# First attention of four: another order of PSUM banks for the key and relative-position blocks

## The diff under test

Only the table of banks of the first attention is changed. K goes through banks 0, 2, 0, 1 instead of staying in bank 2, and G through 1, 2, 1, 2, 1, 1, 1, 2 instead of 1 and 0 in turn. No operation is added, removed or moved in the order of its engine.

```diff
     Layer(0, 64, C, WIDE,
           {(0, 0): "Q", (0, 1): "V", (1, 1): "TV", (2, 0): "WV", (2, 1): "G", (3, 0): "G", (4, 0): "GK", (4, 1): "G",
            (5, 0): "GK", (5, 1): "G", (6, 0): "K", (6, 1): "G", (7, 0): "G", (7, 1): "K"},
-          {"K": [2], "V": [1, 2, 0], "Q": [0], "T": [0], "W": [1], "G": [1, 0]}, {...}),
+          {"K": [0, 2, 0, 1], "V": [1, 2, 0], "Q": [0], "T": [0], "W": [1], "G": [1, 2, 1, 2, 1, 1, 1, 2]}, {...}),
```

## What the kernel has to compute

```python
q = jnp.einsum('bqh,hnd->bqnd', content_stream, Wq)
k = jnp.einsum('bch,hnd->bcnd', context, Wk)
v = jnp.einsum('bch,hnd->bcnd', context, Wv)
r = jnp.einsum('brh,hnd->brnd', position_encoding, Wr)
ac = jnp.einsum('bqnd,bcnd->bnqc', q + content_bias, k)
bd = _rel_shift(jnp.einsum('bqnd,brnd->bnqr', q + position_bias, r), k.shape[1])
ef = jnp.einsum('bqnd,snd->bnqs', q + segment_bias, segment_encoding)
ef = jnp.where(segment_matrix[:, None], ef[..., 1:], ef[..., :1])
scores = (ac + bd + ef) / jnp.sqrt(jnp.float32(D))
scores = scores - NEG * content_mask
probs = jax.nn.softmax(scores, axis=-1)
attn = jnp.einsum('bnqc,bcnd->bqnd', probs, v)
attn_out = jnp.einsum('bqnd,hnd->bqh', attn, Wo)
```

## Baseline

| | |
|---|---|
| median of 3 runs | 5708.93 us (5705.79 to 5712.2) |
| the profiled execution, its own time | 5710.66 us |
| span of the profile | 5708.9 us |
| TensorE matmuls, share of the span | 5092.9 us, 89% |
| VectorE | 3661.9 us, 64% |
| ScalarE | 3281.0 us, 57% |
| GpSimd | 1177.2 us, 21% |
| mean granted TensorE clock | 0.966 |
| VectorE emptying G (L589) | x512, mean 689 ns |
| mask addition on GpSimd (L927) | x128, mean 3015 ns |

### One profiled run, no edit

The page is one execution under the profiler, slowest core; times in us unless marked ns, Lnnn a source line. Parts: engine busy times, 40 slices in busy tenths (PEclk is TensorE's granted clock), DMA queues, the critical chain, the costliest instruction groups (busy, mean ns, idle before and its releaser), DMA issues. The chain is left out here.

```text
span 5708.9 us, 130027 instructions
## 1 busy us (share of the span) xinstructions
PE 5092.9 (89%) x38469; PEld 4719.6 (83%) x38469; DVE 3661.9 (64%) x10398; ACT 3281.0 (57%) x9219; POOL 1177.2 (21%) x836
## 2 busy tenths in 40 slices
PE   2899999999999876999997979999997989999999
PEld 1788888888888776888886869999997978899988
DVE  3666666666666565566666657787876655555555
ACT  3566666666666544444444447777775346666665
POOL 0333333333333200222221012222221000000000
PEclk9999999999999988999998979999998999999999
DMA  4333333333333321212212122222221111111111
GB/s 141 105 103 105 103 105 103 105 103 105 103 105 103 97 75 38 64 49 51 51 50 56 47 83 74 72 75 73 74 76 51 36 42 44 42 43 42 41 43 32
DMA packets 335184, 414.72 MB, mean 73 GB/s; under 512 B 109398, under 2 KB 318544, under 8 KB 335056
## 3 DMA queue, kind: packets, MB, share of 16 engines
q1 hardware_dynamic: 335056, 413.09, 25.9%
HBM read 234.25 MB, written 127.56 MB: 63 GB/s over the span
## 5 line engine op out<-in xcount | busy, mean ns | idle before, releaser
L464 PE MATMUL a_ps<-a_values,a_probsT 121*100 121x64 f32 (+2 forms) x10240 | 1183.1, 245 | 95.0 <-DVE a_probsT L665 75.0
L464 PEld LDWEIGHTS a_ps<-a_values,a_probsT 121*100 121x100 f32 (+1 forms) x10240 | 1099.7, 169 | 188.8 <-DVE a_probsT L665 107.3
L769 ACT ACTIVATE a_scores<-a_scores,a_expbias 100x361 f32<-100x361 f32 (+1 forms) x2048 | 1115.2, 546 | 178.6 <-DVE a_expbias L658 95.8
L449 PE MATMUL a_ps<-w_ident,a_scores 100*121 100x100 f32 (+1 forms) x5120 | 860.1, 266 | 6.2 <-ACT a_scores L769 3.4
L449 PEld LDWEIGHTS a_ps<-w_ident,a_scores 100*121 100x121 f32 (+1 forms) x5120 | 779.1, 186 | 36.4 <-ACT a_scores L769 20.2
L644 DVE CUSTOM_DVE_ANT_0 a_scores<-a_ps,a_mask 100x361 f32<-100x361 f32 x1024 | 543.5, 531 | 250.7 <-PE a_ps L433 201.3
L942 POOL TENSOR_TENSOR a_src_lo<-a_src,a_src_hi 128x724 fp32r<-128x724 f32 (+1 forms) x128 | 193.3, 1510 | 1996.9 <-ACT a_src_hi L874 1996.8
L880 ACT COPY a_probsT<-a_ps 121x300 f32<-121x300 f32 (+1 forms) x1024 | 374.1, 365 | 389.3 <-PE a_ps L449 385.1
L927 POOL TENSOR_TENSOR a_scores<-a_scores,w_cmask 100x1444 f32<-100x1444 f32 x128 | 385.9, 3015 | 946.1 <-DMA a_scores<-relpos_skew 944.5
L665 DVE COPY a_probsT<-a_ps 121x300 f32<-121x300 f32 (+1 forms) x1024 | 422.4, 412 | 222.8 <-PE a_ps L449 222.5
L310 PE MATMUL a_ps<-a_src_hi,w_wk_hi 128*128 128x362 f32 x896 | 333.2, 372 | 161.0 <-DVE a_kstack L595 137.8
(11 more groups left out here) (251 smaller groups left out, 12395.2 us busy)
## 6 DMA issues: line engine op xcount, KB each, us to landing
relpos_skew<-a_relpos SPq DMA_DIRECT2D x128, 718.8 KB
a_scores<-relpos_skew SPq DMA_DIRECT2D x128, 564.1 KB
a_src<-in_ctxT SPq DMA_DIRECT2D x96, 361.0 KB, 3.2
a_rope_swapped<-a_rope_raw SPq DMA_DIRECT2D x512, 50.0 KB
a_ctx_v<-in_ctxT SPq DMA_DIRECT2D x64, 361.0 KB, 3.1
a_rope_kswapped<-a_rope_kraw SPq DMA_DIRECT2D x256, 50.0 KB
a_rope_kswapped<-a_rope_kraw SPq DMA_DIRECT2D x256, 45.1 KB
attn_out<-a_yout SPq DMA_DIRECT2D x96, 100.0 KB
```

Of the source, the lines that this page charges most:

```text
L449: mm = pe.transpose(ptb[i % 2][0:cn, t * T:(t + 1) * T], S[wpar][:, i, c0:c0 + cn], W["ident"][0:T, 0:T])
L464: mm = pe.matmul(out, PT[i % 2][0:cn, t * T:(t + 1) * T], v, start=(t == 0), stop=(t == last))
L769: act.activation(s, s, ACT.Exp, bias=nb[wpar][:, i:i + 1], scale=1.0, accum_out=sums[wpar][:, i:i + 1]).then_inc(probs.sem, 1)
```

## Timing with the edit

Slower: a run takes 0.68% more time than it did.

The changed kernel takes 5747.68 us (5731.14 to 5761.61, 6 runs) against 5710.16 us (5700.37 to 5717.62, 6 runs) before: ratio 1.0068, 95% interval 1.0048 to 1.0088. It is slower by about 37 us. The two profiles differ by 33.3 us, and all of that lies in the first attention: from the first to the last emptying of the queries' bank (L580, once a step) it took 132.4 to 1928.5 us, 1796.1 us, before, and 133.5 to 1963.4 us, 1829.9 us, after.

What follows compares the result with a forecast made beforehand. A loop from L387 through memory and the mask addition back to L387 was taken to bound the step: 11.94 + 11.07 + 3.00 + 1.94 = 27.95 us. Only about 0.1 us slack in some steps would go: 5705 us, range 5680 to 5722.

Steps and rivals of the forecast that it cites:

- the key blocks' waits: First attention, L310 waiting for VectorE's L595, 113.9 us between 430 and 2000 us; claimed to go, about 2 us a step.
- the loop: First attention, L387 through relative-position blocks, memory, mask addition and first score back to L387; claimed to fill the whole 27.95 us step.
- The sum 11.94 + 11.07 + 3.00 + 1.94 = 27.95 us: Loop terms: L387 to fourth relative-position block emptied, way through memory, mask addition, then its end to the next L387.
- its first term: 11.94 us, from L387's start at 1015.48 to the fourth relative-position block emptied at 1027.42.
- The way to slower that it did name: Second half's store, now earlier, delays the first half's load by 0.2 us a step: 5720 us; slower given 0.15.

## Looking back

### Why the prediction was wrong

**What it said.** The prediction was no change, 5705 us within 5680 to 5722, from two statements: TensorE's waits for VectorE to empty key blocks (about 2 us of a 28 us step) would go, and this would win nothing, since the step is held by a loop that goes from the transposes of the output (L387) over four relative-position blocks, their store and skewed load, the mask addition, the first score and the emptying of the queries' bank back to L387.

**What held.** The waits moved as said, and the loop does hold the step. Between 430 and 2000 us the key blocks' waits went from 113.9 us to none, and TensorE waited before L387 for 99.2 us instead, 1.87 us a step on average. Where the changed kernel ran at full clock, its steps took 28.15 us, or 28.78 us where VectorE also sums the context (every second step), about as before (28.13 and 28.92). With VectorE emptying the queries' bank before the first score, which opens the loop, the changed banks took 5595.37 us, 1.9% less than the kernel before on the same chip (5703.22 us); with that reorder and the old banks it stayed at 5699.14 us, ratio 0.9997.

**The step that failed.** The sum 11.94 + 11.07 + 3.00 + 1.94 = 27.95 us took its first term, L387 to the fourth relative-position block emptied, over unchanged from a trace in which TensorE stood still for at most 1.1 us at a time in this stretch. It treated where TensorE waits as free of cost, as long as the loop is no longer, and its one price for a slower kernel was a delayed load. But three waits of up to 1 us, spread over the step, became one of 1.87 us on average, and in 25 of 50 steps between 400 and 1900 us the granted clock then fell from 2.4 to 1.2 GHz for the matmuls behind it, which belong to the loop. This is the main cause of the slower kernel: the first term became 13.54 instead of 11.95 us in steps without the context sum, 14.34 instead of 12.76 with it. Half of the steps longer by about 1.5 us is 0.75 us a step; the average step rose by 0.69 us (28.52 to 29.21), and the first attention by 33.8 us, where the medians differ by 37.

**That it is this** is shown by adding work: with 1.4 us of matmuls more just ahead of the wait and the same new banks, the kernel took 5688.71 us, ratio 0.9966 to the kernel before on the same chip, with no step between 400 and 1900 us at half clock, against 1.0068 without the added work. The Trainium skill, "TensorE: Matmul & The Clock Gate", section "HAM oscillation — how this bites in real kernels", describes a loop in which a DMA wait of about 3 to 5 us in each round lets the clock fall, so that the cost is paid in every round and not once. The trace agrees in that the cost comes back through the loop, but differs in size: waits of 1.67 to 2.39 us cost the clock here, in 25 rounds of 50, and the measurement decides.

**The way to slower that it did name**, the earlier store of the second half delaying the first half's load by 0.2 us a step, was not it. The store did start 1.35 us earlier after the load (2.9 instead of 4.25 us), but from that load to the mask addition it took 5.35 us in steps without the context sum and 5.36 us in those with it, against 5.42 and 5.27 before.

**What was not settled**: the kernel with the added work came out 0.34% under the kernel before, where equal times were expected. On the chip of that run the load until the mask addition was about 0.2 us shorter than on the chip on which the two kernels were compared, with either table of banks, which makes the loop shorter than the key blocks' limit of the old table there (28.22 against 28.45 us a step); that fits the difference, but the kernel before has no profile on that chip. What decides, besides its length, whether a wait costs the clock is open too.

### What to carry to other kernels

Before a wait on TensorE is taken away, look for the loop that the step goes round in: if the wait lies beside the loop, its time does not vanish but collects at the point where the loop closes, and a collected wait can cost clock where the scattered ones did not. Here the bank order was worth 1.9% only with a second edit that moved one emptying ahead of the wait on the mask; each edit without the other won nothing or lost 0.7%. Read the granted clock of the stage along with its waits, and split the steps by it.

### What the runs showed of the hardware that was not expected

A wait of about 2 us is enough to cost TensorE its clock, but not every time: between 400 and 1900 us of the changed kernel the waits before L387 in steps that then ran at half clock lay between 1.67 and 2.39 us, 2.05 on average, those in steps that kept the clock between 1.29 and 2.42 us, 1.68 on average. With waits of at most 1.1 us (the kernel before) or 0.9 us (the changed banks with the added matmuls) no step between 400 and 1900 us ran at half clock. Nor did one up to 1870 us with the changed banks and the queries' bank emptied early, where every second step has a wait of 1.28 us on average and 1.7 us at most. The length of the wait alone therefore does not decide. Where the clock fell, the value matmuls of 512 columns start 0.42 to 0.43 us apart instead of 0.23 to 0.24, and a step pays 1.4 to 1.55 us.
